# Experts of a token ordered by number, tile-wise waits between the passes, and overlapping last tiles in a mixture-of-experts kernel

### Which function is being tuned?

```python
x = x + gnn(layernorm(x), adj)          # convolution over nodes, messages, GRU gates
flat = layernorm(x).reshape(-1, C)      # 16384 tokens of 128
probs = softmax(flat @ router_w.T)      # 8 experts
topk_probs, topk_idx = top_k(probs, 2)
topk_probs = topk_probs / (sum(topk_probs) + 1e-09)
gates = einsum('nk,nke->ne', topk_probs, onehot(topk_idx))
h = silu(flat @ w1) * (flat @ w3)       # per expert, 341 wide
x = x + einsum('ne,nec->nc', gates, h @ w2)
```

### What was edited?

The two experts of a token are taken in the order of their numbers instead of their scores, so that no token's first expert is expert 7 and none's second is expert 0; a pass has 70 tile slots. The weights are swapped to match. Before a second-pass tile is loaded, the sync queue waits for the count of first-pass scatters that `first_done` holds for it. The last tile of a region is moved back so that it ends with the region's last row; rows that it shares with the tile before are sent to trash rows by masks (`kept`, `thrown`). The fills of the regions' ends by row number are gone; zero fills at fixed rows run in the convolution-weight stage. In the steps of the gates loop behind the last group, TensorE gets products that nothing reads (`rest`).

```diff
-    NT = N // TW + NE - 1
+    NT = N // TW + NE - 2
...
             def fill(k, row):
 
                 to, c0, c1 = fills[k]
-                sp.dma_start(to[bass.ds(row, TW), :].rearrange("(r p) c -> p r c", p=P),
-                             filler[:, c0:c1].unsqueeze(1).to_broadcast([P, GT, c1 - c0])).then_inc(fill_landed[k], 16)
+                sp.dma_start(to[row:row + TW, :].rearrange("(r p) c -> p r c", p=P),
+                             zeros[:, c0:c1].unsqueeze(1).to_broadcast([P, GT, c1 - c0])).then_inc(fill_landed, 16)
...
-                    for k in range(TOPK):
-                        fill(k, 0)
...
+                if n - C2R <= NE:
+                    for k in range(TOPK):
+                        fill(k, max(0, (n - C2R) * REGION - TW))
...
-            sp.wait_ge(fill_row_ready, 1)
-            def fill_rows(k):
-                _, at = nc.values_load_multi_w_load_instructions(fill_row[0:1, k, :], engines=[mybir.EngineType.SP], min_val=0, max_val=XROWS - TW)
-                return at
-
-            for row in fill_rows(0):
-                fill(0, row)
-            row_second = fill_rows(1)
             sp.wait_ge(routed_landed, 1)
-            sp.wait_ge(fill_landed[0], (NE + 1) * 16)
+            sp.wait_ge(fill_landed, TOPK * (NE + 1) * 16)
             sp.wait_ge(table_ready, 1)
...
+                if not st.bounded and st.which == 1 or st.bounded and st.g() + st.left() > NT:
+                    if st.bounded:
+                        sp.wait_ge(table_ready, 2)
+                    _, held["first"] = nc.values_load_multi_w_load_instructions(
+                        first_done[0:1, bass.ds(st.g(), st.left())], engines=[mybir.EngineType.SP], min_val=16, max_val=16 * (NT + 1))
+
+            def first_of(st):
+
+                return held["first"][st.par % TU]
...
-                if st.bounded and st.g() < NE:
-                    fill(1, row_second[st.g()])
-                if st.bounded and st.g() == NT:
-                    sp.wait_ge(fill_landed[1], (NE + 1) * 16)
-                    for lane in range(SL):
-                        sp.wait_ge(out_scattered[lane], scattered_before(NT, lane))
                 if st.has(0):
                     l, q, k = st.lane(0, TL), st.lane(0, TT), int(st.second(0))
                     after_apart(sp, h13_ps, (st.g(-TT) + 1) * EC)
+                    if k:
+                        for lane in range(SL):
+                            after_apart(sp, out_scattered[lane], first_of(st))
...
+                    for k, op in enumerate((ALU.min, ALU.max)):
+                        ins = dve.tensor_tensor(ordered[:, :, k], topi[:, :, 0], topi[:, :, 1], op)
+                    sorted_choices = mark(ins)
+                    for k, op in enumerate((ALU.is_lt, ALU.is_gt, ALU.is_lt)):
+                        ins = dve.tensor_tensor(sides[:, :, k], topi[:, :, 0], topi[:, :, 1], op)
+                    sided = mark(ins)
+                    after_apart(dve, pick_step, sorted_choices)
                     for k in range(TOPK):
                         ins = dve.tensor_tensor(picks[p][:, :, k, :], enum[:, :].unsqueeze(1).to_broadcast([P, GB, NE]),
-                                                topi[:, :, k:k + 1].to_broadcast([P, GB, NE]), ALU.is_equal)
+                                                ordered[:, :, k:k + 1].to_broadcast([P, GB, NE]), ALU.is_equal)
                     ins.then_inc(picks_ready, 1)
...
+                    after_apart(dve, pick_step, sided)
+                    for k in range(TOPK):
+                        ins = dve.scalar_tensor_tensor(out=shares[:, :, k, :], in0=lexp[:, :, 0:TOPK], scalar=1.0 / WS, in1=sides[:, :, k:k + TOPK],
+                                                       op0=ALU.mult, op1=ALU.mult)
+                    shared = mark(ins)
...
+                    after_apart(dve, pick_step, shared)
+                    weighed = mark(dve.tensor_reduce(weight, shares, AX.X, ALU.add))
...
-                    after_apart(dve, pick_step, inverted)
+                    after_apart(dve, pick_step, weighed)
                     for k, at in enumerate((G1, G2)):
-                        ins = dve.scalar_tensor_tensor(out=r[:, :, at], in0=lexp[:, :, k], scalar=1.0 / WS, in1=dinv, op0=ALU.mult, op1=ALU.mult)
+                        ins = dve.tensor_tensor(r[:, :, at], weight[:, :, k], dinv, ALU.mult)
                     ins.then_inc(slots_ready, 1)
...
-            dve.tensor_copy(fill_row[:, :, :], totals).then_inc(fill_row_ready, 1)
...
+            tstep(dve.tensor_scalar(within[:, :, 0], past[:, :, 0], -1.0, 1.0, ALU.mult, ALU.add))
+            dve.tensor_tensor(within[:, :, 1:NE], past[:, :, 0:NE - 1], past[:, :, 1:NE], ALU.subtract)
+            tstep(dve.tensor_copy(ends, totals))
+            tstep(dve.tensor_tensor(within, within, ends, ALU.mult))
+            tstep(dve.tensor_reduce(tile_last, within, AX.X, ALU.add))
+            tstep(dve.scalar_tensor_tensor(out=tile_last, in0=tile_last, scalar=float(-TW), in1=tile_f, op0=ALU.add, op1=ALU.min))
             dve.tensor_scalar(tile_cols[:, 1, :], tile_e, float(NE - 1), None, ALU.min)
-            dve.scalar_tensor_tensor(out=tile_cols[:, 0, :], in0=tile_e, scalar=float(NE), in1=tile_f,
+            dve.scalar_tensor_tensor(out=tile_cols[:, 0, :], in0=tile_e, scalar=float(NE), in1=tile_last,
                                      op0=ALU.is_lt, op1=ALU.mult).then_inc(tile_cols_ready, 1)
+            tstep(dve.tensor_tensor(twice, tile_f, tile_last, ALU.subtract))
+            tstep(dve.tensor_scalar(twice, twice, float(TW), None, ALU.min))
+            for c in range(TOPK):
+                ins = dve.tensor_scalar(twice_diag[:, c, :], ident[:, :], twice[:, c:c + 1], None, ALU.mult)
+            ins.then_inc(twice_ready, 1)
+            tstep(dve.tensor_tensor(needed, past[:, 1, :], tiles[:, 0, :], ALU.mult))
+            tstep(dve.tensor_reduce(tile_needs, needed, AX.X, ALU.add))
+            dve.tensor_scalar(tile_needs, tile_needs, 1.0, None, ALU.add).then_inc(tile_cols_ready, 1)
             tstep(dve.memset(exp_row, 0.0))
+            tstep(dve.memset(first_done[:, :], 16.0))
...
+            dve.wait_ge(tile_cols_ps, 2)
+            tstep(dve.tensor_copy(first_done[:, NT:TOPK * NT], bank[6][0:1, 0:NT]))
+            dve.tensor_scalar(first_done[:, NT:TOPK * NT], first_done[:, NT:TOPK * NT], 1, 4, ALU.logical_shift_right, ALU.logical_shift_left).then_inc(table_ready, 1)
+            dve.wait_ge(twice_ps, 1)
+            kept_v, thrown_v = [a.rearrange("p (k t b) -> p k t b", k=TOPK, b=GT) for a in (kept, thrown)]
+            twice_all = bank[7][:, 0:TOPK * P].rearrange("p (k t) -> p k t", k=TOPK)[:, :, 0:NT]
+            for b in range(GT):
+                dve.tensor_scalar(kept_v[:, :, :, b], twice_all, tile_part[:, b:b + 1], -1.0, ALU.is_le, ALU.mult)
+                for c in range(TOPK):
+                    for t0 in range(2):
+                        lane = (c * NT + t0) % 2 * GT + b
+                        ins = dve.tensor_scalar(thrown_v[:, c, t0:NT:2, b], twice_all[:, c, t0:NT:2], tile_part[:, b:b + 1], trash[:, c, lane:lane + 1], ALU.is_gt, ALU.mult)
+            tstep(ins)
...
-                t0 = GT * ((st.par + off) % (SL // GT))
-                dve.tensor_tensor(dest[d], tile[l][:, :, (D1, D2)[k]].bitcast(I32), trash[k][:, t0:t0 + GT], ALU.min)
+                mine = bass.ds(st.g(off) * GT, GT)
+                dve.tensor_tensor(dest[d], tile[l][:, :, (D1, D2)[k]].bitcast(I32), kept[:, mine], ALU.bitwise_and).then_inc(dest_ready, 1)
                 after(dve, y_ps, st.g(off) + 1)
                 for b in range(GT):
                     g1 = (G1, G2)[k]
+                    if b:
+                        after_apart(dve, dest_ready, st.g(off) + 1)
+                        dve.tensor_tensor(dest[d], dest[d], thrown[:, mine], ALU.bitwise_or)
...
+            def rest(st, products):
+                if st.bounded and st.g() > NG:
+                    pe.wait_ge(ysum_ready, NG)
+                    keep_busy(products, 0)
...
+                    rest(st, 4)
...
                 if st.has(-4):
+                    rest(st, 6)
                     after(pe, picks_ready, g(-4) + 1)
...
                 if st.has(-3):
+                    rest(st, 6)
                     after(pe, xn2_ready, g(-3) + 1)
...
+            pe.wait_ge(tile_cols_ready, 2)
+
+            pe.transpose(bank[6][0:1, 0:P], tile_needs, ident[:, :]).then_inc(tile_cols_ps, 1)
+            pe.wait_ge(twice_ready, 1)
+
+            pe.matmul(bank[7][:, 0:TOPK * P], ones[:, :], twice_diag[:, :, :], start=True, stop=True).then_inc(twice_ps, 1)
             pe.wait_ge(zt_ready, NG)
-            keep_busy(48)
+            keep_busy(24)
```

More of the change, by code:

```diff
@@ L37 @@
 CARRIED = ROW - X2
-FAR = 1 << 23
 LANES = 4
@@ L90, in build @@
     XROWS = (NE + 1) * REGION
-    NT = N // TW + NE - 1
+    NT = N // TW + NE - 2
     assert out.shape[0] == N + W and 64 < HL <= P
```

(44 more changed lines are left out.)

### Where does the old version spend its time?

The page is one execution under the profiler, slowest core; times in us unless marked ns, Lnnn a source line. Parts: engine busy times, 40 slices in busy tenths (PEclk is TensorE's granted clock), DMA queues, the critical chain, the costliest instruction groups (busy, mean ns, idle before and its releaser), DMA issues.

```text
span 1216.4 us, 37113 instructions
## 1 busy us (share of the span) xinstructions
PE 1078.6 (89%) x9558; PEld 811.1 (67%) x9559; DVE 922.3 (76%) x3404; ACT 758.5 (62%) x1784; POOL 698.4 (57%) x761
## 2 busy tenths in 40 slices
PE   3899999899999899999999469999999489999994
PEld 2677777665955455555555338888888478888884
DVE  4688888668637788888888627888888378888884
ACT  2688778677436767776777516666666256666662
POOL 4155555402614788888888824566666436666664
PEclk9899999999999999999999669999999799999998
DMA  6966666543675788778773159887889245554552
GB/s 174 244 201 212 216 205 200 188 124 79 200 222 167 191 198 198 196 200 192 201 196 97 66 151 227 207 219 201 209 217 209 90 107 133 126 128 111 132 135 54
DMA packets 288539, 207.55 MB, mean 171 GB/s; under 512 B 149959, under 2 KB 265138, under 8 KB 288466
## 3 DMA queue, kind: packets, MB, share of 16 engines
q1 hardware_dynamic: 270962, 161.52, 52.4%
q0 software_dynamic: 17504, 45.13, 11.6%
HBM read 94.56 MB, written 88.67 MB: 151 GB/s over the span
## 4 chain that ended last, share of the span: by engine, by line
PE 50%; issue 13%; DVE 11%; DMA 10%; POOL 8%; SPq 5%; ACT 2%; DVEq 0%; POOLq 0%; ACTq 0%
PE bank L1628 6%; DMA routed<-work,spare 6%; PE bank L1630 6%; PE bank L1629 6%; PE bank L1643 3%; PE bank L1642 3%; PE bank L1644 3%; POOL routed L846 3%; PE bank L1450 3%; DVE spare L1045 2%; PE bank L1418 2%; POOL out_dram L881 2%; SPq L730 2%; PE bank L1437 2%; PE bank L1411 2%
## 5 line engine op out<-in xcount | busy, mean ns | idle before, releaser
L1004 ACT ACTIVATE slots<-bank 128x256 f32<-128x256 f32 x426 | 163.3, 383 | 205.2 <-PE bank L1630 195.2
L1628 PE MATMUL bank<-slots,spectral 128*128 128x256 f16 x852 | 235.6, 277 | 32.0 <-DMA slots<-joined 15.9
L1324 DVE SCALAR_TENSOR_TENSOR slots<-bank,slots 128x256 f32<-128x256 f32 x426 | 178.7, 419 | 110.6 <-ACT slots L1004 101.2
L1629 PE MATMUL bank<-slots,spectral 128*128 128x256 f16 x852 | 234.6, 275 | 0.0
L1630 PE MATMUL bank<-slots,work 128*128 128x256 f16 x852 | 234.4, 275 | 0.0
L881 POOL DMA_INDIRECT joined<-work,slots x142 | 141.0, 993 | 112.1 <-issue 61.0
L881 POOL DMA_INDIRECT out_dram<-work,slots x142 | 140.7, 991 | 105.9 <-issue 57.7
L1009 ACT ACTIVATE slots<-slots 128x256 f16<-128x256 f32 x426 | 174.2, 409 | 5.8 <-DVE slots L1324 5.8
L1330 DVE TENSOR_TENSOR slots<-slots 128x256 f16<-128x256 f32 x426 | 176.6, 414 | 0.0
L1642 PE MATMUL bank<-spectral,slots 128*128 x852 | 152.3, 219 | 7.0 <-DVE slots L1330 3.9
L846 POOL DMA_INDIRECT routed<-work,spare x128 | 134.8, 1053 | 33.1 <-issue 30.6
(11 more groups left out here) (259 smaller groups left out, 2889.8 us busy)
## 6 DMA issues: line engine op xcount, KB each, us to landing
saved_states<-slots SPq DMA_DIRECT2D x32, 768.0 KB, 4.6
slots<-saved_states SPq DMA_DIRECT2D x32, 768.0 KB, 6.1
work<-routed SPq DMA_DIRECT2D x71, 260.0 KB
xring<-in_x_dram SPq DMA_DIRECT2D x64, 256.0 KB, 2.9
work<-joined SPq DMA_DIRECT2D x71, 130.0 KB
conv_spectrum<-xring SPq DMA_DIRECT2D x33, 256.0 KB, 2.3
work<-in_adj_dram SPq DMA_DIRECT2D x32, 256.0 KB, 3.6
work<-conv_spectrum SPq DMA_DIRECT2D x32, 256.0 KB
```

The costliest lines, as they stand in the source:

```text
L1004: act.activation(act1[c], h1_of(st, 0, c), ACT.Silu, scale=1.0 / WS).then_inc(act1_ready, 1)
L1324: dve.scalar_tensor_tensor(out=hid[c], in0=h3_of(st, off, c), scalar=1.0 / WS, in1=act1[c], op0=ALU.mult, op1=ALU.mult).then_inc(hid_ready, 1)
L1628: pe.matmul(o, hi[:, at], xh, start=True, stop=False)
L1629: pe.matmul(o, hi[:, at], xl, start=False, stop=False)
```

### What were the times without the change?

| what | before |
| --- | --- |
| median of 3 runs | 1221.67 us |
| profiled execution, its own time | 1218.28 us |
| span of the profiled execution | 1216.4 us |
| mean granted TensorE clock | 0.963 |
| TensorE busy | 1078.6 us (89%) |
| VectorE busy | 922.3 us (76%) |
| ScalarE busy | 758.5 us (62%) |
| GpSimd busy | 698.4 us (57%) |

### Did it help?

New time over old: 1.0063, so slower.

| | before | changed |
| --- | --- | --- |
| median (14 runs each) | 1222.71 us | 1229.38 us |
| ratio to before | 1 | 1.0063, 95% interval 1.0038 to 1.0087 |
| span of the profiled execution | 1216.4 us | 1230.6 us |
| mean granted TensorE clock | 0.963 | 0.971 |

The kernel became slower by 0.6%. The profiled execution of before took 1218.3 us, 4 us less than its median, and that of the changed kernel 1232.6 us, 3 us more than its own; so differences between the two traces add up to 14 us where the medians differ by 6.7.

The account below looks back on a forecast made before the run. The prediction took the end as a chain of gates, first and second pass, with TensorE 98% busy in the tiles. Sum: 1221.7 - 20 - 6 - 9 + 10, about 1197 us, between 1184 and 1211 us.

Parts of the forecast that it names:

- the switch between the passes: Between first and second pass of expert tiles: TensorE starves about 22 us; ordered experts were to give 20 us back.
- the stretch from gates to tiles: Between gates and tiles: moving the fills saves 15.6 us of sync queue work, of which 9 us were counted.
- the gates loop: 32 gates steps, eight more short VectorE operations each: about 0.9 us a step, partly absorbed; charged 0.3 us, 10 us.
- one tile less in each pass: Both passes of expert tiles: each loses one tile of 36 matmuls, 3.1 us, so 6 us for two.
- the rival: Second pass: VectorE's added operation or shared DMA engines slow it; blocks stay about 28.7 us, time about 1229 us; no chance given.
- VectorE's extra operation: In each expert tile: one more VectorE operation, claimed to hide under TensorE, 98% busy, so at no cost.

### Why was the prediction wrong: the second pass got a new pace-maker?

The forecast was 1197 us, within 1184 to 1211, so faster than before; the kernel took 1229.4 us and was slower. The sum had four terms: the switch between the passes, the stretch from gates to tiles, the gates loop, and one tile less in each pass. The traces and runs bear out three of them; the fourth, the tiles, was half seen. The sum lacked the one that decided.

**The missing term, and the main cause.** The forecast took 20 us off for the wait between the passes and let the second pass run on at TensorE's pace of 3.1 us a tile. It counted what the finer waits take away and not what carries them: a register load of the wait count and four waits with four counter increments for every tile, all on the sync queue, which also issues every load of the pass. Before, that queue had 12 us of slack in 200 us of the second pass. The additions took 3.0 us more between blocks of eight tiles (gap 8.6 against 5.6 us; 2.7 us of it are the loads, as the gap is 5.9 us without them) and 0.25 us more a tile, and the queue became the slowest: 28.6 us for eight tiles instead of 25.2. The switch from the last result of the first pass to the first of the second gave 21.6 us, and the second pass took back 21.1 us in spite of one tile less. With both the loads and the waits of each tile replaced by two waits the kernel took 1207.4 us, a ratio of 0.984 (0.978 to 0.990) to before, against the changed kernel's 1.006; with the waits kept and only the loads gone, 0.989 (0.985 to 0.993). With the single wait of before put back the ratio was 0.996 (0.993 to 0.999): the finer waits made the changed kernel slower than no finer waits would have.

That the fault is VectorE's added operation in each tile, or that reads and scatters share the DMA engines, was the rival, and it is excluded: with the queue relieved by the two waits and that operation in place TensorE was back at 1144 matmuls in 100 us.

The step that failed is thus that the second pass was left at TensorE's pace, with the queue's added loads and waits at nothing. The forecast asked whether VectorE's extra operation hides under a TensorE that is 98% busy, and it does; the same question was not put to the queue. The rows of the queue's own waits would have answered it: 12 us of slack over some 64 tiles is 0.2 us a tile, less than the added 0.25 us and 3.0 / 8 = 0.4 us.

**The switch, 20 us: right** (21.6 us in the trace). Not all of it is the wait's doing: with the single wait back in the changed kernel the switch was only 13.5 us dearer than with the two waits (21.8 against 8.3 us). Part of the rest is a shift, not a gain: there the last first-pass result started 18 us after the queue's last first-pass load, in before 13 us.

**Gates to tiles, 9 us: right** (23.0 to 14.2 us). The moved fills cost something at their new place: TensorE waits for blocks of convolution weights, and the gates begin 3.3 us later in the trace. That wasn't in the sum, and it wasn't tried by itself; two kernels with the fills of before differ by 4 us there, 347.9 and 351.9 us, while the four with moved fills have 355.2 to 357.2.

**One tile less in each pass, 6 us: half seen.** With the queue relieved by the two waits the second pass took 213.6 us for 70 tiles against 217.2 for 71. In the first pass the tile's gain was lost at its end, where the loop passes into straight code. The wait counts are loaded there too: the eight tiles at that border took 31.5 us in the changed kernel, 28.3 and 28.7 us in the kernels with two waits and with constant counts, and 24.8 us in before (by the starts of their results). The rest stays open.

**The gates loop, 10 us: right in size, too simple in kind.** With the eight operations alone added to the kernel before, the time rose by 0.72%, 8.8 us (4.8 to 13.0). In the seventeen steps of the middle the median step rose from 10.29 to 10.59 us, the 0.3 us that was charged (eight operations at 0.12 us are 1.0 us, not 0.9, less 0.7 absorbed). But in the traces the first six steps with picks (the choice of the experts) lengthened by 8.7 us together in the changed kernel, and parts of them run at the lower clock, behind stretches in which TensorE stood still for VectorE; before shows no drop there. The operations themselves are cheaper than the 0.12 us supposed: from the first of three comparisons to the operation behind them pass 0.24 us in the changed kernel (570.82 to 571.06 us). The Trainium skill's Vector Engine (DVE) Microarchitecture Reference, section Measured stream behaviour on trn2, gives about 75 ns an instruction after queue overlap, beside about 1 ns a column; the trace agrees for these four columns, with starts 0.08 us apart.

A sign that is easily missed: the queue that limited the second pass does not look busy. Its load slices fill 8 x 1.6 = 12.8 of 28.6 us for eight tiles; the rest is register loads, waits and their steps. The Trainium skill's Perfetto Trace Analysis, section What "DMA-bound" means, has the issuing sequencer among the possible limits and gives solid DMA slices on its track as the sign; here the slices fill 45% and the queue limits all the same, and the measurement decides. The better sign was that no wait of its own was seen while TensorE waited 20.3 us in 200 for its loads.

Without the queue's added work the change gives 1.6% (1.0 to 2.2), where the forecast's own terms come to 25 of 1221.7 us, 2.0%. That lies within the interval. The 3.3 us of the fills and the first pass's lost tile may make up the difference, but that is only argued.

### What carries over to other kernels?

A finer wait isn't free: count the instructions that it puts on the engine that must wait, for every tile, and hold them against that engine's slack in that stage, which the rows of its own waits show. Where a few coarse waits already let the next stage start, as two did here for data spread about evenly, a table of counts in registers is not worth its loads. A queue that is never seen waiting, while an engine waits for its loads, is the limit, even when its slices leave gaps.

### What was not expected of the hardware?

- Eight counts more to load into registers cost the sync queue 2.7 us in each block of eight tiles (gap 8.6 us with the counts loaded, 5.9 us with the same waits against constants), a little more than two transposing loads (1.2 us each). Only 0.53 us of it is the load itself; the rest is register operations, (2.7 - 0.5) / 8, about 0.27 us for each count. Four waits with four counter increments cost 0.25 us (2.55 against 2.30 us a tile), though no wait is seen in the queue.
- The lower clock came into the gates loop with short operations on another engine: with the gates' ordering alone added to the kernel before, TensorE was busy 2.4 us of five (430 to 435 us), and the five after had a mean granted clock of 0.69, where the kernel before was busy 4.5 us and kept 1.00. It does not follow each time: in the kernel with two waits, 2.6 us busy (485 to 490 us) were followed by five at 1.00. At the lower clock each matmul of 512 columns took 0.43 us in the chain of the changed kernel (453.4 to 456.0 us), where the same matmuls of before started 0.21 us apart at the full clock (562.25 and 562.46 us).
